# Second attention: value buffer in key-then-head order, read in runs of ten rows, with fewer waits ahead of a barrier

## What was changed

The rows of the value buffer are ordered by key and then head (even heads, then odd ones), so a store writes 4 KB in one piece for each key where it wrote eight rows of 512 bytes. A load gives partition p the rows 10p to 10p+9: 123 partitions with 5120 bytes each, and one last partition with two rows, where it was nine tiles of 128 rows of 512 bytes and one of 80. The softmax tile takes the same order: one head's 77 numbers now lie 16 elements (64 bytes) apart, and TensorE turns columns that lie 10 apart. The last waits for the stores, and the weight loads, leave `combine`; each load in the loop waits for the stores of its batch.

```diff
@@ combine
-                pool.memset(g.raw_values[i][:, NT1 - 1, :], 0.0).then_inc(pad_done, 1)
+                pool.memset(g.raw_values[i][P - 32:P], 0.0).then_inc(pad_done, 1)
+            pool.wait_ge(pad_done, 2)
@@
-                sp.dma_start(g.values1[b].rearrange("(h o k) d -> o k h d", o=2, k=M)[odd],
+                sp.dma_start(g.values1[b].rearrange("(k o h) d -> o k h d", o=2, k=M)[odd],
                              staged[n % 4][:]).then_inc(stored[n % 4], 16)
@@
-            for i in range(2):
-                load_expert(sp, io, LAYER1_EXPERTS, i, g.expert_w[i], g.expert1_w_loaded[i])
-            for i in range(4):
-                sp.wait_ge(stored[i], 16 * JOBS // 4)
@@ load_values
-    rows = g.values1.rearrange("b n d -> (b n) d")[bass.ds(b * N1, N1), :]
-    sp.dma_start(g.raw_values[i][:, 0:NT1 - 1, :],
-                 rows[0:(NT1 - 1) * P, :].rearrange("(t p) d -> p t d", p=P)).then_inc(g.values_loaded[i], 16)
-    sp.dma_start(g.raw_values[i][0:LAST1, NT1 - 1, :], rows[(NT1 - 1) * P:N1, :]).then_inc(g.values_loaded[i], 16)
+    rows = g.values1[b] if isinstance(b, int) else \
+        g.values1.rearrange("b n d -> (b n) d")[bass.ds(b * N1, N1), :]
+    sp.dma_start(g.raw_values[i][0:ROWS1 - 1].rearrange("p t d -> p (t d)"),
+                 rows[0:(ROWS1 - 1) * NT1, :].rearrange("(p t) d -> p (t d)", t=NT1)).then_inc(g.values_loaded[i], 16)
+    sp.dma_start(g.raw_values[i][ROWS1 - 1:ROWS1, 0:LAST1].rearrange("p t d -> p (t d)"),
+                 rows[(ROWS1 - 1) * NT1:N1, :].rearrange("(p t) d -> p (t d)", t=LAST1)).then_inc(g.values_loaded[i], 16)
@@ attention1
-        by_head = [w[:, 0:N1].rearrange("p (h k) -> p h k", k=M) for w in weights]
+        by_head = [w[:, 0:N1].rearrange("p (k h) -> p h k", k=M) for w in weights]
+        by_key = [w[:, 0:N1].rearrange("p (k h) -> p k h", k=M) for w in weights]
+        by_tile = [w[:].rearrange("p (r t) -> p t r", t=NT) for w in weights]
@@
+                    for odd in range(2):
+                        sp.wait_ge(g.values_stored[2 * i + odd], (turn + 1) * 16)
                     sp.wait_ge(v_lo, b - 1)
                     load_values(sp, g, b, i)
 
+            for i in range(2):
+                load_expert(sp, io, LAYER1_EXPERTS, i, g.expert_w[i], g.expert1_w_loaded[i])
             turns(step, sp)
@@
                             last = pe.transpose(chunk(p)[:, (t - a) * P:(t - a + 1) * P],
-                                                weights[i][:, t * P:(t + 1) * P], g.ident[:])
+                                                by_tile[i][:, t, :], g.ident[:])
```

More of the change, by code:

```diff
@@ L621, in evacuation @@
             return ps[:, :, 0:half].rearrange("p n (b k) -> p n b k", k=M), \
-                g.keys1[:, :, head(j), :].view("p (n b) k -> p n b k", n=2), 1.0
+                g.keys1[:, :, head(j) % 2 * (H1 // 2) + head(j) // 2, :].view("p (n b) k -> p n b k", n=2), 1.0
         def turned_ps(d):
@@ L1123, in combine @@
         gathered = c.sb("gathered", [P, TT, TOPK, D])
-        staged = [c.sb(f"vstage{i}", [M, H1 // 2, D]) for i in range(4)]
+        staged = g.staged_values
         xn = c.sb("xn1", [P, TT, D])
@@ L1131, in combine @@
         pe_done, copied = c.sem("v_pe"), c.sem("v_copied")
-        stored = [c.sem(f"v_stored{i}") for i in range(4)]
+        stored = g.values_stored
         var_done, rstd_done, bias_done, pad_done = (c.sem("v_" + n) for n in ("var", "rstd", "bias", "pad"))
@@ L1242 @@
 NT1 = -(-N1 // P)
-LAST1 = N1 - (NT1 - 1) * P
+ROWS1 = -(-N1 // NT1)
+LAST1 = N1 - (ROWS1 - 1) * NT1
 def load_values(sp, g, b, i):
-    rows = g.values1.rearrange("b n d -> (b n) d")[bass.ds(b * N1, N1), :]
-    sp.dma_start(g.raw_values[i][:, 0:NT1 - 1, :],
-                 rows[0:(NT1 - 1) * P, :].rearrange("(t p) d -> p t d", p=P)).then_inc(g.values_loaded[i], 16)
-    sp.dma_start(g.raw_values[i][0:LAST1, NT1 - 1, :], rows[(NT1 - 1) * P:N1, :]).then_inc(g.values_loaded[i], 16)
+    rows = g.values1[b] if isinstance(b, int) else \
[4 more added lines that the diff above has]
+                 rows[(ROWS1 - 1) * NT1:N1, :].rearrange("(p t) d -> p (t d)", t=LAST1)).then_inc(g.values_loaded[i], 16)
 def attention1(core, g, io):
@@ L1260, in attention1 @@
         c = core.scope(stack)
-        NT, LAST = NT1, LAST1
+        NT, ROWS = NT1, ROWS1
         CHUNKS = [(0, 4), (4, 8), (8, NT)]
@@ L1271, in attention1 @@
         den, rden = c.sb("den1", [P, H1]), c.sb("rden1", [P, H1])
-        weights = [c.sb(f"weights1_{i}", [P, NT * P]) for i in range(2)]
-        by_head = [w[:, 0:N1].rearrange("p (h k) -> p h k", k=M) for w in weights]
+        weights = [c.sb(f"weights1_{i}", [P, ROWS * NT]) for i in range(2)]
+        by_head = [w[:, 0:N1].rearrange("p (k h) -> p h k", k=M) for w in weights]
+        by_key = [w[:, 0:N1].rearrange("p (k h) -> p k h", k=M) for w in weights]
+        by_tile = [w[:].rearrange("p (r t) -> p t r", t=NT) for w in weights]
         weightsT = c.split("turned1", [P, NT * P])
@@ L1289, in chunk @@
             a, z = CHUNKS[p]
-            return g.psum[:, 3 + p, 0:(z - a) * P]
+            return g.psum[0:ROWS, 3 + p, 0:(z - a) * P]
         def output(i):
@@ L1328, in _ @@
             for i in range(2):
-                pool.memset(weights[i][:, N1:NT * P], 0.0).then_inc(pad_done, 1)
+                pool.memset(weights[i][:, N1:ROWS * NT], 0.0).then_inc(pad_done, 1)
             def step(turn, i, new, old):
@@ L1337, in step @@
                 pool.wait_ge(rden_done, b + 1)
-                pool.tensor_tensor(by_head[j], by_head[j], rden[:].unsqueeze(2).to_broadcast([P, H1, M]),
+                pool.tensor_tensor(by_key[j], by_key[j], rden[:].unsqueeze(1).to_broadcast([P, M, H1]),
                                    ALU.mult).then_inc(norm_done, 1)
@@ L1352, in step @@
                         act.wait_ge(turned, (b - 2) * NC + p + 1)
-                        act.copy(weightsT.hi[:, a * P:z * P], chunk(p)).then_inc(hi_done, 1)
+                        act.copy(weightsT.hi[0:ROWS, a * P:z * P], chunk(p)).then_inc(hi_done, 1)
                 if middle(turn, i, new):
@@ L1395, in step @@
                         dve.wait_ge(hi_done, (b - 2) * NC + p + 1)
-                        dve.tensor_tensor(weightsT.lo[:, a * P:z * P], chunk(p), f32(weightsT.hi[:, a * P:z * P]),
+                        dve.tensor_tensor(weightsT.lo[0:ROWS, a * P:z * P], chunk(p), f32(weightsT.hi[0:ROWS, a * P:z * P]),
                                           ALU.subtract).then_inc(lo_done, 1)
@@ L1453, in step @@
                         for t in range(a, z):
-                            rows = P if t < NT - 1 else LAST
-                            last = matmul3(pe, output(i), weightsT[0:rows, t * P:(t + 1) * P],
-                                           values[i][0:rows, t, :], start=t == 0, stop=t == NT - 1)
+                            last = matmul3(pe, output(i), weightsT[0:ROWS, t * P:(t + 1) * P],
+                                           values[i][0:ROWS, t, :], start=t == 0, stop=t == NT - 1)
                     last.then_inc(pv_done, 1)
@@ L1861, in alloc @@
     g.values_loaded = [core.sem(f"values_loaded{i}") for i in range(2)]
+    g.values_stored = [core.sem(f"values_stored{i}") for i in range(4)]
     g.expert_in_zeroed = core.sem("expert_in_zeroed")
@@ L1887, in flamingo @@
             g.raw_values = [c1.sb(f"vraw{i}", [P, NT1, D]) for i in range(2)]
+            g.staged_values = [c1.sb(f"vstage{i}", [M, H1 // 2, D]) for i in range(4)]
             combine(core, g, io)
```

## The computation

```python
def _L1_xattn_ref(x, context, Wq, Wk, Wv, Wo, bo):
    HEADS, DIM_HEAD = 16, 64
    B, Nq, _ = x.shape            # 8, 128 (x is 8 x 128 x 128)
    Nk = context.shape[1]         # 77
    q = (x @ Wq).reshape(B, Nq, HEADS, DIM_HEAD).transpose(0, 2, 1, 3)
    k = (context @ Wk).reshape(B, Nk, HEADS, DIM_HEAD).transpose(0, 2, 1, 3)
    v = (context @ Wv).reshape(B, Nk, HEADS, DIM_HEAD).transpose(0, 2, 1, 3)
    attn = softmax(q @ k^T * SCALE, axis=-1)
    out = (attn @ v).transpose(0, 2, 1, 3).reshape(B, Nq, HEADS * DIM_HEAD)
    return out @ Wo + bo

x = x + tanh(g_xattn[1]) * _L1_xattn_ref(_layernorm(x), ctx_768, ...)
```

## The kernel as it stood

| what | us |
|---|---|
| median of 3 runs | 575.08 |
| span of the profiled execution | 589.5 |
| 16 copies to the staging tiles (L1197): busy | 16.0 |
| the same: idle ahead of them, waiting for TensorE | 15.7 |
| the same: idle ahead of them, "remote" (a store that has to land) | 10.8 |
| SyncE's queue: from the first to the end of the twelfth store (L1179) | 316.52 to 345.12 |
| SyncE's queue: the six loads of expert weights | 354.42 to 357.89 |
| first matmul of the second attention | 359.16 |
| first instruction of the block after it | 431.85 |
| shares of the span: PE, DVE, ACT, POOL | 87%, 69%, 55%, 43% |

### Its profile

One profiled execution on the slowest core, in us unless ns is written; L12 is line 12 of the kernel. 1 busy time (PEld: TensorE's weight loads), 2 busy tenths in 40 slices (PEclk: granted clock), 3 DMA queues, 4 the chain that ended last, 5 costly groups with the idle time before them and its releaser, 6 DMA issues. The chain is left out here.

```text
span 589.5 us, 9904 instructions
## 1 busy us (share of the span) xinstructions
PE 512.6 (87%) x3050; PEld 453.4 (77%) x3050; DVE 407.6 (69%) x803; ACT 321.4 (55%) x690; POOL 251.8 (43%) x218
## 2 busy tenths in 40 slices
PE   3989999999999698579998474899858999999996
PEld 3968999999999587578885243789846768888885
DVE  3677887788887773458882422899556687777776
ACT  2456676666666332467663253566426465756652
POOL 1005565554654327046535620677422054444320
PEclk9999999999999766579998685699758999999999
DMA  9002000000000401134514375223000422221101
GB/s 260 14 20 72 1 1 3 1 0 0 0 0 0 143 10 53 32 105 148 159 45 133 112 224 161 78 82 99 1 1 0 128 90 90 89 68 51 62 34 36
DMA packets 48773, 38.43 MB, mean 65 GB/s; under 512 B 4069, under 2 KB 41509, under 8 KB 48741
## 3 DMA queue, kind: packets, MB, share of 16 engines
q1 hardware_dynamic: 42157, 33.06, 18.6%
q10 hardware_dynamic: 5560, 2.89, 1.9%
q0 software_dynamic: 1024, 2.10, 1.2%
HBM read 28.76 MB, written 9.27 MB: 65 GB/s over the span
## 5 line engine op out<-in xcount | busy, mean ns | idle before, releaser
L406 POOL TENSOR_TENSOR sb_weights<-sb_weights,sb_rden 128x616 f32<-128x616 f32 x64 | 77.7, 1214 | 67.1 <-DVE sb_rden L507 67.1
L1717 DVE TENSOR_TENSOR sb_fhidden<-sb_fsilu,ps_all 128x512 f32<-128x512 f32 x64 | 43.9, 685 | 32.4 <-ACT sb_fsilu L1647 29.4
L1525 POOL TENSOR_TENSOR sb_fws_lo<-sb_expert_w,sb_fws_hi 128x512 fp32r<-128x512 f32 x22 | 33.9, 1540 | 67.4 <-ACT sb_fws_hi L1522 66.7
L494 DVE TENSOR_REDUCE sb_neg_max<-ps_all 128x1 f32<-128x616 f32 x64 | 51.1, 799 | 12.1 <-PE ps_all L80 11.6
L1647 ACT ACTIVATE sb_fsilu<-ps_all 128x512 f32<-128x512 f32 x64 | 38.1, 597 | 34.5 <-PE ps_all L80 34.0
L78 PE MATMUL ps_all<-sb_xn2T_hi,sb_fws_hi 128*128 128x512 f32 x128 | 52.0, 406 | 3.7 <-DVE sb_fhidden L1717 3.7
L1704 DVE TENSOR_TENSOR sb_fhid_lo<-sb_fhidden,sb_fhid_hi 128x512 fp32r<-128x512 f32 x64 | 53.9, 842 | 0.8 <-ACT sb_fhid_hi L1635 0.7
L482 ACT ACTIVATE sb_weights<-ps_all,sb_neg_max 128x616 f32<-128x616 f32 x64 | 50.5, 788 | 6.0 <-DVE sb_neg_max L494 6.0
L80 PE MATMUL ps_all<-sb_xn2T_hi,sb_fws_lo 128*128 128x512 f32 x128 | 50.7, 396 | 0.0
L79 PE MATMUL ps_all<-sb_xn2T_lo,sb_fws_hi 128*128 128x512 f32 x128 | 50.6, 395 | 0.0
L1635 ACT CAST sb_fhid_hi<-sb_fhidden 128x512 fp32r<-128x512 f32 x64 | 39.5, 617 | 14.4 <-DVE sb_fhidden L1717 14.4
(11 more groups left out here) (297 smaller groups left out, 1657.2 us busy)
## 6 DMA issues: line engine op xcount, KB each, us to landing
sb_expert_w<-in_L_ffn_W_dram SPq DMA_DIRECT2D x24, 256.0 KB, 3.2
values<-sb_vstage SPq DMA_DIRECT2D x16, 308.0 KB
sb_vraw<-values SPq DMA_DIRECT2D x8, 576.0 KB, 4.3
sb_spread<-mix SPq DMA_DIRECT2D x8, 512.0 KB, 4.3
sb_expert_w<-in_L_ffn_w_gate_dram SPq DMA_DIRECT2D x8, 256.0 KB, 4.2
sb_expert_w<-in_L_ffn_w_up_dram SPq DMA_DIRECT2D x8, 256.0 KB, 4.6
sb_expert_w<-in_L_ffn_w_down_dram SPq DMA_DIRECT2D x8, 256.0 KB, 5.2
expert_in<-sb_zeros SPq DMA_DIRECT2D x8, 160.0 KB, 8.9
```

Of the source, the lines that this page charges most:

```text
L406: pool.tensor_tensor(w, w, rden[:, u % 4:u % 4 + 1].to_broadcast([P, KEYS]), ALU.mult).then_inc(norm_done, 1)
L494: dve.tensor_reduce(neg_max[:, s % 2:s % 2 + 1], scores(s), AX.XY, ALU.max, negate=True).then_inc(max_done, 1)
L1717: dve.tensor_tensor(hidden[u % 2][:], silu[u % 2][:], up_bank(u, 1), ALU.mult).then_inc(mult_done, 1)
```

## Forecast, written ahead of the run

The prediction took gathers to set the pace at the end of combine and loads on three DMA engines to slow the attention loop: -11 + 7 = -4, so 571 us, range 561 to 583.

## Measured

The kernel now needs 2.6% more time.

The changed kernel takes 589.16 us, the median of 5 runs (585.39 to 590.42), against 573.94 us before in the same comparison (5 runs, 573.12 to 580.49). The ratio is 1.0261, with a 95% interval of 1.0232 to 1.0291: slower by 15 us, outside the predicted range of 561 to 583.

What follows compares the result with a forecast made beforehand.

Steps and rivals of the forecast that it cites:

- the 64-byte steps: Exponentials, sums and subtractions in the attention loop: no row prices them; a microsecond or two a batch mostly hides under slower loads.
- The rival that the prediction named: Attention loop: strided softmax work doubles, adding 3 us to each of 8 batches, for 588 us; slower by over 2%: 0.10.
- the gain of 11: End of combine: about 12 us removed, of which the larger clearing on GpSimd may give 1 back.
- the loss of 24: Attention loop: strided softmax work adds 3 us to each of 8 batches beyond what the loads hide.
- The other half of that rival: Alternative way to 588 us: TensorE's gaps hold its clock at half; slower by over 2% had chance 0.10.
- The loads: Value loads in the loop: three engines, 8.8 to 9.6 us each, so the last value product ends 5 to 8 us later.
- The forecast of 12 us: End of combine: gathers set the pace instead of stores and waits, attention starts near 347 instead of 359.16 us.
- GpSimd's larger clearing: In combine: the larger clearing on GpSimd may give back 1 us of the gain of about 12.

## Afterwards

### Why the prediction was wrong

**What cost the time.** The changed kernel takes 589.16 us against 573.94, and the main cause is the new order of the softmax tile. With keys outermost, a head's 77 numbers lie 16 elements, 64 bytes, apart in SBUF. ScalarE's exponential over 924 of them went from 982 to 1865 ns, VectorE's sum and subtraction from 1105 and 1121 to 1756 each. The sum, the subtraction and the exponential follow each other in one chain with the rest of VectorE's work on a batch, and VectorE had 0.4 us of gaps in it, so a batch went from 6.75 to 8.75 us (1.3 for the two operations of VectorE, 0.7 for the exponential), and the second attention from 72.4 to 88.4. The kernel before with that order alone, and nothing else of the attention changed, has an attention of 88.5 us and takes 590.13 us; the changed kernel with head-then-key order and loads cut to use all 16 engines has 72.5 us and takes 570.42. That isolates the order. The order also made GpSimd's normalisation longer, 2251 to 2811 ns, and no run separates that from the steps, but the chain that sets the batch doesn't wait for it; it adds 0.6 us once, at the start of the stage, where TensorE waits for it.

**The step that failed: the 64-byte steps were given no price.** The prediction said that no row prices them and that a microsecond or two a batch "most hides under the slower loads". The slowdown was 2.0 us a batch, as large as that sentence allowed, but it set the pace and the loads hid under it: the steps make a batch 8.75 us, the loads on three engines 8.0. Both limits run in parallel, so the larger counts in full, and it was the one left out of the sum. The rival that the prediction named, strided softmax work that adds 3 us a batch for 588 us, was the right mechanism with 3 us where 2.0 were measured, and "slower by over 2%" stood at a chance of 0.10. That its time came within 2 us of the measured one is luck: 575 - 11 + 24 gives 588, and both the gain of 11 and the loss of 24 were 8 us too large. The other half of that rival, a clock of TensorE held down by its gaps, didn't set the pace: between 358 and 394 us the mean granted clock was 0.78 to 0.94 in three kernels with the new order, and their attention took 88.3 to 88.5 us. Behind the last batch's sum it cost about 1.3 of the 16 us, as TensorE ran the next value product at 0.50 throughout, where in the kernel before part of it ran at 1.00.

The Trainium skill ("SBUF — State Buffer", section "Specifications (TRN2)") says that SBUF has lines of 16 bytes, that full bandwidth needs at least two accesses in a line, and that each step to a new line pays a penalty. The runs agree: every number here is on a line of its own, and the operations took 1.6 times (VectorE, whether it reads or writes so) and 1.9 times (ScalarE, which does both) as long. No run here shows at which step the penalty begins.

**The loads: mechanism right, size a little high, place in the sum wrong.** The prediction took it that 123 = 3 x 41 partitions leave three of 16 DMA engines. The trace has 18.1% of 16 engines, 2.9, at up to 79 GB/s, so 8.0 us for a load where 8.8 to 9.6 was said; each engine moved 26 GB/s with pieces of 5120 bytes, not 21.8. It forecast 5 to 8 us for this. With adjacent softmax numbers and the three engines kept, the attention did grow by 5.6 us, to 78.0. That this lies within 5 to 8 is in part luck, as it came with loads 8 us apart and not 9: an estimate from these figures is 5 us more with five more gaps of 1 us. And in the changed kernel it was worth nothing: cutting the load into 112 and 11 partitions let it move in about 2.5 us, and the attention stayed at 88.3.

The Trainium skill ("DMA: Bandwidth & Descriptors", section "Why a DMA increments its semaphore by 16 and not by 1") gives the rule: the largest number up to 16 that divides the slowest dimension of both sides. By that rule 123 partitions get three engines and 112 get all 16; the traces agree with both, with 2.9 engines busy for the first and slices over 90% busy for the second.

**The gain of 11 us in combine was mis-sized: it measured 2.9.** The stage had been read from an execution whose span, 589.5 us, was 15 us over its runs, and in which combine took 46.4 us. The execution of the same kernel that spans 571.1 us has 39.0, and the changed kernel 36.1. The length forecast for the changed stage was near: the first score matmul at 347 is 34.3 us after the stage's first matmul, 35.3 with the larger clearing, and it measured 36.1. What failed is the length that it was taken from: 46.4 us of a long execution, in a sum that starts from the 575 us of ordinary ones. What the moved waits take away was seen rightly: from the finished input to the first score matmul there are 0.7 us instead of 4.9, and the kernel before with the moved waits alone gains them, 570.56 us. The forecast of 12 us added to this the time that stores had held up the copies (10.8 us of waiting in that execution), but in the execution of 571.1 us the gathers and the normalisation set when the input is ready: the input is ready 34.1 us after the stage's first matmul before, and 35.4 in the changed kernel. So the larger pieces had nothing more to give. Alone in the kernel before they leave combine at 36.3 us, as the queue of SyncE is through sooner; together with the moved waits the two gains are one: 35.3 us with the waits moved alone, 36.1 with both. GpSimd's larger clearing (2.26 us, before 0.35) put the first gather 0.7 us later from the stage's first matmul (304.33 - 301.83 against 303.27 - 301.48); how much of that reached the end isn't settled, as the input's place moved between 34.1 and 35.4 us among kernels with and without it.

**In sum:** -2.9 in combine and +16.0 in the attention, where the prediction had -11 and +7. The two errors, 8 us and 9 us, point the same way.

### What to carry to other kernels

Before a layout is changed for the sake of a transfer, list every operation that walks the tile the other way and price its steps: here 4 KB pieces saved under 3 us once, and numbers 64 bytes apart cost 2 us a batch on the chain that sets the pace, the larger part of 16 us in all. When two slowdowns act on one pipelined stage, compute the length of a batch under each and take the larger, rather than letting the one whose price is known hide the other. And where the profiled execution is 15 us over the median of the runs, a saving read from its stages is not to be taken off the median: here combine was 46.4 us in it and 39.0 in an ordinary one. A load that leaves most DMA engines idle, as one of 123 partitions did, is cut (here as 112 + 11).

### What the runs showed that was not expected

- GpSimd's normalisation over 1232 numbers slowed from 2251 to 2811 ns though it reads and writes them side by side: only the loop changed, from 16 heads of 77 with one factor each to 77 keys with the 16 factors in turn. The VectorE operations of the batch are slower in these kernels too, and no run separates the two.
- Value loads on three DMA engines hold up what is issued behind them: in the changed kernel one of the six expert weight loads took 6.78 us to issue on SyncE's queue. With the value loads cut in two and nothing else changed, the same one took 0.51, and in the kernel before with the moved waits alone 0.50.

```profile
339.02 6.78 SPq L527 DMA_DIRECT2D sb_expert_w<-in_L_ffn_w_gate_dram  x1
```

- Larger pieces alone, with every wait left where it was, brought combine from 39.0 to 36.3 us, a microsecond less than moving the waits did (35.3).
